# TensorE multiplies constants ahead of each chunk's first replication

### What is the reference?

```python
h = layernorm(x) * (1 + ca) + sa
# the mixer, for 8192 tokens, D = 128, N = 16
lifted  = tanh(relu(h @ Wl1 + bl1) @ Wl2 + bl2)
x_trans = relu(concat([h, lifted]) @ Wf1 + bf1) @ Wf2 + bf2
Bm, Cm  = x_trans @ W2 + b2, x_trans @ W3 + b3
delta   = softplus(x_trans @ W1 + b1)
dA      = exp(-celu(delta[..., None] * A))              # tokens x 128 x 16
h_new   = dA * state_init + x_trans[..., None] * (delta[..., None] * Bm[..., None, :])
x = x + ga * einsum('bln,bldn->bld', Cm, h_new)
h = layernorm(x) * (1 + cb) + sb
# the mixture of experts: each token goes to the best of 8
x = x + gb * (gelu(h @ W1[e] + b1[e]) @ W2[e] + b2[e]) * gate
```

### Which lines change?

A step `warm` is put into each chunk's turn, in slot -0.32, directly ahead of the first `reps` batch. It waits until the chunk before has done all its `arg` steps, and then does three fp32 matmuls of the 128 x 128 identity with 256 columns of constants into the first half of bank `ps_d[0]`. Nobody reads the result; the batch behind it overwrites the bank. No other engine's program is changed.

```diff
 TENSOR_SLOTS = dict(
-    reps=(-0.31, 3.5, 7.27, 8.44, 11.92, 13.68), ...
+    warm=-0.32, reps=(-0.31, 3.5, 7.27, 8.44, 11.92, 13.68), ...
...
+                def warm():
+
+                    e.wait_ge(arg_ready, NG * c.n)
+                    for _ in range(3):
+                        e.matmul(ps_d[0][:, 0:256], ident, consts[:, C_SEL:C_SEL + 256], start=True, stop=True)
+
                 def reps(batch):
                     if batch == BATCHES[0]:
                         e.wait_ge(delta_ready, c.n + 1)
...
                 return placed(
                     TENSOR_SLOTS,
...
-                    turn=turn, z1=z1, ...
+                    warm=warm, turn=turn, z1=z1, ...
```

More of the change, by code:

```diff
@@ L91 @@
 TENSOR_SLOTS = dict(
-    reps=(-0.31, 3.5, 7.27, 8.44, 11.92, 13.68), summed=(13.82, 15.34, 16.04, 18.43), turn=-31.4, z1=-28.72,
+    warm=-0.32, reps=(-0.31, 3.5, 7.27, 8.44, 11.92, 13.68), summed=(13.82, 15.34, 16.04, 18.43), turn=-31.4, z1=-28.72,
     z2=-28.27, z3=-19.36, z4=-17.72, z5=-17.41, zb=-8.05, zc=-13.79, s=-6.02, turn_h2=29.52, back_h2=31.05,
@@ L778, in chunk_steps @@
                     reps=[lambda b=b: reps(b) for b in BATCHES], summed=[lambda k=k: summed(k) for k in range(NK)],
-                    turn=turn, z1=z1, z2=z2, z3=z3, z4=z4, z5=z5, zb=zb, zc=zc, s=s, turn_h2=turn_h2, back_h2=back_h2, logits=logits,
+                    warm=warm, turn=turn, z1=z1, z2=z2, z3=z3, z4=z4, z5=z5, zb=zb, zc=zc, s=s, turn_h2=turn_h2, back_h2=back_h2, logits=logits,
                     ranks=ranks, turn_o=[lambda j=j: turn_o(j) for j in range(J)])
```

### Where does the old version spend its time?

The page is one execution under the profiler, slowest core; times in us unless marked ns, Lnnn a source line. Parts: engine busy times, 40 slices in busy tenths (PEclk is TensorE's granted clock), DMA queues, the critical chain, the costliest instruction groups (busy, mean ns, idle before and its releaser), DMA issues.

```text
span 752.6 us, 12891 instructions
## 1 busy us (share of the span) xinstructions
PE 621.4 (83%) x3444; PEld 335.2 (45%) x3444; DVE 514.1 (68%) x1535; ACT 505.1 (67%) x995; POOL 450.7 (60%) x268
## 2 busy tenths in 40 slices
PE   2667789889898898998989988897675499999994
PEld 2321234233442334333333433332224498999993
DVE  3786776686867767577685776866645466876683
ACT  1327778787787878778787787876641366666662
POOL 0004565686776866768776686776873145755573
PEclk9969979898797988979888798896765699999997
DMA  8900000010010100101011010110101535444440
GB/s 271 351 23 1 0 1 0 1 42 30 15 42 0 42 18 24 42 0 42 1 41 42 0 42 0 43 42 1 43 21 64 140 110 144 135 122 125 121 122 6
DMA packets 25309, 43.48 MB, mean 58 GB/s; under 512 B 5676, under 2 KB 17711, under 8 KB 25152
## 3 DMA queue, kind: packets, MB, share of 16 engines
q1 hardware_dynamic: 18880, 26.32, 12.0%
q0 software_dynamic: 6400, 16.82, 6.2%
HBM read 24.74 MB, written 18.91 MB: 58 GB/s over the span
## 4 chain that ended last, share of the span: by engine, by line
PE 64%; ACT 11%; DVE 9%; issue 8%; POOL 3%; DMA 3%; SPq 1%; DVEq 0%; ACTq 0%; POOLq 0%
PE ps_d L714 14%; PE ps L798 8%; PE ps_o L722 5%; PE ps L679 4%; PE ps L703 4%; ACT u L568 3%; DVE u L980 3%; PE ps L680 3%; ACT u L575 3%; PE ps L669 2%; PE ps L665 2%; PE ps L688 2%; DMA rows<-row,slot 2%; PE ps_o L808 2%; PE ps L808 2%
## 5 line engine op out<-in xcount | busy, mean ns | idle before, releaser
L1203 POOL TENSOR_TENSOR u<-u,crep 128x1024 f32<-128x1024 f32 x128 | 302.1, 2365 | 192.8 <-ACT u L575 191.0
L980 DVE SCALAR_TENSOR_TENSOR u<-ps_d,a_pos,u 128x512 f32<-128x512 f32 x256 | 181.1, 746 | 102.4 <-ACT u L568 101.1
L568 ACT ACTIVATE u<-ps_d,a_neg 128x512 f32<-128x512 f32 x256 | 160.1, 686 | 61.5 <-PE ps_d L714 60.3
L714 PE MATMUL ps_d<-delta,consts 32*128 32x512 f32 x512 | 132.7, 751 | 38.7 <-DVE u L980 38.5
L575 ACT ACTIVATE u<-u 128x1024 f32<-128x1024 f32 x128 | 135.4, 1058 | 9.0 <-DVE u L980 8.2
L1223 POOL DMA_INDIRECT out_dram<-u x72 | 84.7, 1176 | 72.9 <-DVE u L1187 46.4
L627 ACT ACTIVATE u<-ps,x_in 128x128 f32<-128x128 f32 x288 | 82.4, 369 | 50.5 <-PE ps L798 48.0
L798 PE MATMUL ps<-u,x_in 128*128 128x128 f32 x576 | 78.2, 280 | 7.8 <-issue 6.5
L714 PEld LDWEIGHTS ps_d<-delta,consts 32*128 32x128 f32 x512 | 34.6, 211 | 107.6 <-DVE u L980 72.1
L1214 POOL DMA_INDIRECT rows<-row,slot x64 | 63.8, 997 | 28.0 <-issue 16.4
L798 PEld LDWEIGHTS ps<-u,x_in 128*128 128x128 f32 x576 | 71.7, 196 | 8.9 <-issue 7.3
(11 more groups left out here) (175 smaller groups left out, 1028.9 us busy)
## 6 DMA issues: line engine op xcount, KB each, us to landing
u<-rows SPq DMA_DIRECT2D x72, 192.5 KB, 2.5
ffn<-ffn_W_dram SPq DMA_DIRECT2D x2, 2048.0 KB, 19.6
x_in<-x_dram SPq DMA_DIRECT2D x1, 3584.0 KB, 13.6
rows<-pad SPq DMA_DIRECT2D x8, 192.5 KB, 5.4
out_dram<-u POOLq DMA_INDIRECT x72, 2.9
rows<-row,slot POOLq DMA_INDIRECT x64, 2.8
consts<-consts_dram SPq DMA_DIRECT2D x1, 760.0 KB, 4.9
x_in<-x_dram SPq DMA_DIRECT2D x2, 256.0 KB, 3.4
```

The lines of the kernel that those rows point to most:

```text
L568: e.activation(u[:, k, qd, :], ps_d[BANK[i]][:, :], ACT.Exp, scale=a_neg[:, NK * qd + k:NK * qd + k + 1]).then_inc(e_ready, 1)
L714: e.matmul(ps_d[BANK[i]][:, :], sel[rows_of, i // NQ, :], delta[rows_of, c.q, :], start=True, stop=True).then_inc(rep_ready, 1)
L980: e.scalar_tensor_tensor(out=u[:, k, qd, :], in0=ps_d[BANK[i]][:, :], scalar=a_pos[:, g:g + 1], in1=u[:, k, qd, :], op0=ALU.mult, op1=ALU. ...
L1203: e.tensor_tensor(u[:, k, q0:q1, :], u[:, k, q0:q1, :], crep[:, c.q, :].unsqueeze(1).broadcast_to([P, q1 - q0, CH]), ALU.mult)\
```

### How long did it take before?

| | us |
|---|---|
| median of 3 runs | 751.85 |
| lowest to highest | 750.49 to 752.8 |
| the profiled execution | 755.04 |
| its span | 752.6 |
| TensorE matmuls busy | 621.4 (83%) |
| VectorE busy | 514.1 (68%) |
| ScalarE busy | 505.1 (67%) |
| GpSimd busy | 450.7 (60%) |

### What was predicted before the run?

TensorE was taken to set the pace in the chunk stage, with no idle time at the change. 751.85 us + 25.5 for the matmuls - 2.5 absorbed = about 775 us, range 764 to 783.

### Did it help?

Slower: a run takes 3.3% more time than it did.

| | before | after |
|---|---|---|
| median of 4 runs, us | 752.33 | 778.85 |
| lowest to highest, us | 750.49 to 753.69 | 776.83 to 780.48 |
| the profiled execution, us | 755.04 | 776.83 |
| its span, us | 752.6 | 775.0 |
| TensorE matmuls busy, us | 621.4 | 644.3 |

The kernel is slower: the ratio is 1.0331, with a 95% interval of 1.03 to 1.0363. The profiled execution of the kernel before, at 755.04 us, is longer than all of its four timed runs, and that of the changed kernel is the shortest of its four. The new step is L709; the replication is now L720 and the sums are L728.

What follows compares the result with a forecast made beforehand.

Steps and rivals of the forecast that it cites:

- No wait for delta: Ahead of the first replication in the chunk stage: TensorE has no idle time there, so the new matmuls fill no hole.
- 1.6 us a chunk, 25.5 us in all: Ahead of the first replication: three 256-column matmuls at about 0.53 us each delay what follows; sixteen chunks give 25.5 us.
- The later wait keeps its size: Before the fourth replication batch: TensorE's 1.8 us wait for VectorE starts from the third replication, also pushed back, so stays.
- "A few us either way" for the clock: After the later hole: the low clock stretch stays, with a few us either way over all chunks.
- "Some 2 to 3 us" taken back in the first chunk and the last two: First chunk and last two: longer waits for VectorE there absorb part of the added time, some 2 to 3 us.
- The sum: Whole kernel: 751.85 + 25.5 - 2.5 = about 775 us; chance of slower by over 0.3%: 0.91.
- The way to a faster kernel that it named: Later hole: added activity keeps the clock high, giving back 4 us a chunk; 725 to 740 us; chance of faster 0.06.

### Why was the prediction right, and which of its terms were not?

**The main cause.** The three matmuls take 1.49 us of TensorE in every chunk at a place where TensorE has no idle time, and 16 x 1.49 = 23.9 us is the bulk of the measured loss (752.33 to 778.85 us, ratio 1.0331, 1.03 to 1.0363). Two runs isolate it. With the same three matmuls moved into TensorE's 1.8 us wait before the fourth replication batch they added 0.18 us a turn directly, and the kernel took 754.17 us against 753.28 (ratio 0.9986, 0.9952 to 1.0019). With three matmuls as wide and in the same place, but each on 32 rows of the array so that they run at the same time, it took 755.22 us against 753.28. The cost follows the amount: one, two, three and six matmuls lengthened the stretch of the turn that holds them by 0.63, 1.06, 1.49 and 3.28 us on average (2.78 us with six in the turns where the clock stayed high in it), and with one and two the kernel took 760.76 and 769.39 us against 753.28 and 753.39.

**No wait for delta.** The prediction read from the timeline that TensorE doesn't wait for delta before the first replication. Right: the new matmuls follow the sum before them directly, and the replication starts 1.49 us later than it would.

**1.6 us a chunk, 25.5 us in all.** Right within a tenth, at 23.9 us: the prediction took the size from a 512-column matmul of the same kind (1.06 us), and the matmuls measured 1.49 us a chunk.

**The later wait keeps its size.** The prediction said that TensorE's wait before the fourth replication batch starts from the third, which is pushed back as well. Right: TensorE is still idle there for 1.81 us in nearly all turns, and up to the same step near the end of the stage such waits sum to 31.8 us after the change and 32.5 us before.

**"A few us either way" for the clock.** The prediction left the clock out of its sum, and in the trace it is 6.6 us. In this stage TensorE's clock drops to the low level (granted clock 0.50) after that 1.81 us wait. A turn is one round of TensorE's fixed order of steps, with one replication of a chunk in it; the part of it from the fourth replication batch to the product for delta holds the low stretch. Before, the low stretch was short in some turns and long in others, and that part of the turn took 14.70 us on average (14.0 to 15.7). After the change it took 15.63 us on average, and 15.5 to 15.7 us in ten turns out of ten. Over the twelve turns from the second on the trace shows 24.5 us more than before (379.4 to 403.9 us), of which 12 x 1.49 = 17.9 us are the matmuls and the other 6.6 us lie in that part. It is not a rule that added work does this: with six matmuls in place of three that part fell to 13.98 us on average, and the kernel took 783.04 us (ratio 1.0374). With three matmuls one replication batch later it was 14.92 us and 771.22 us. There it ran through 13.9, 15.0, 15.3 and 15.7 us again and again, a pattern of four turns. What sets the length of the low stretch in a turn is not shown; that it repeats so suggests that it depends on where the wait falls in a rhythm of the clock's own.

The Trainium skill (TensorE: Matmul & The Clock Gate, "What's actually happening") says that the window in which the chip looks at TensorE's activity is free-running and doesn't reset when a kernel starts. These patterns fit that, but no run here shows the window itself, nor why the turn of 34.1 us meets the long stretch each time.

**"Some 2 to 3 us" taken back in the first chunk and the last two.** Between the two traces it is 8.1 us, but most of that can't be put down to the change. Outside the twelve turns the changed kernel has four more of the new steps, 6.0 us, and its trace is 2.1 us shorter there all the same: 3.7 us are missing ahead of these turns and 4.4 us behind them.

Of the 3.7 us, 2.0 us are there before the first of the new matmuls of the chunk stage has run: TensorE's product for delta (L688), just ahead of it, starts at 55.53 us, and at 57.52 us in the kernel before. That is a difference in how the two executions began.

Of the 4.4 us, 3.7 us are two waits of TensorE. Before, ScalarE waited for a store to DRAM in the last turns (total us, times, longest; ScalarE's waits from 495 to 560 us of the kernel before):

```profile
ACT row L581 <- DMA rows<-row,slot: 3.9, 2, 2.0
```

and TensorE's waits behind it were 3.58 and 4.75 us. The same two steps before and after the change:

```profile
514.20 2.08 PE L714 MATMUL ps_d<-delta,consts 32*128 32x512 f32 x6 [3.58 <-DVE u L980]
543.75 2.08 PE L714 MATMUL ps_d<-delta,consts 32*128 32x512 f32 x6 [4.75 <-DVE u L980]
...
538.71 1.13 PE L720 MATMUL ps_d<-delta,consts 32*128 32x512 f32 x6 [1.81 <-DVE u L986]
566.13 2.08 PE L720 MATMUL ps_d<-delta,consts 32*128 32x512 f32 x6 [2.87 <-DVE u L986]
```

It is not shown that the change took these waits for the store away by being later. With the three matmuls on 32 rows each, a kernel whose span is within 1.8 us of the one before, ScalarE waited 0.4 us for the store in all. With the matmuls moved into the later wait (span 752.0 us) it was 0.4 us too, and with one, three and six matmuls at the place of the change nothing. The two long waits stand in the one trace of the kernel before, whose execution was longer than its four timed runs. Between the medians, which don't hang on one trace, what is taken back is 23.9 + 6.6 - 26.5 = 4.0 us if the clock's 6.6 us is typical. The term of 2 to 3 us was thus too small by 1 to 2 us rather than by 5 or 6, and where the rest of it arises is open.

**The sum.** The prediction added 25.5 for the matmuls and took off 2.5, 23 us in all; the medians are 26.5 us apart. Between the profiled spans (752.6 and 775.0 us) it is 23.9 + 6.6 - 8.1 = 22.4 us. The 6.6 and the 8.1 us are what is left in the turns and outside them when the matmuls are taken off, so that this sum must come out and proves nothing. The prediction's main term was right. That its total is as close as 4 us owes something to luck: the clock's 6.6 us, left at zero, are in part made up for by 1.6 us too many for the matmuls and by 1 to 2 us too few taken back.

**The way to a faster kernel that it named**, that activity keeps the clock high through the later wait, did not happen where the change stands. It happens if the same matmuls fill that wait: the mean granted clock rose from 0.861 to 0.909, and the stretch of the turn from the fourth replication batch to the product for delta fell by 1.66 us. The time was 754.17 us against 753.28 all the same. The prediction priced a low clock at 4 us a chunk. As TensorE's own time that was near for the long low stretches: from the fourth batch until it had to wait for x_trans TensorE took 10.1 us at the high clock and 14.8 us with the long low stretch (13.05 - 2.91 and 15.6 - 0.82). What was wrong is that the turn gets it all. TensorE's next wait, for ScalarE's x_trans, grows from 0.82 to 2.9 us, so that the turn gains only 1.0 to 2.6 us there (13.05 us at the high clock, 14.05 to 15.6 us otherwise), and the clock then falls in that wait, which costs 2.26 us more. In the trace x_trans is late because VectorE's normalisation of x meets GpSimd's multiply behind the faster TensorE and takes 3.27 us instead of 1.11. That the collision alone holds x_trans back was read from the trace and not tried by moving it away.

### What carries over to other kernels?

Before adding filler work to TensorE, look in the timeline for the idle time that it is to fill: a semaphore wait in the code is no idle time if the engine always comes later than the signal. Filler costs its full duration where there is none (1.49 us a turn here) and next to nothing directly where it fits into a wait (0.18 us), and if it can be split over row groups it costs about a third (0.43 us). To cut a periodic stage into stretches between fixed lines of the timeline and to compare their lengths tells a fixed cost from one that comes and goes with the clock. A higher granted clock is not yet time saved: see which wait grows in its place. And before a difference of a few us at the start or end of two traces is put down to a change, look for it in the trace of a third kernel.

### What did the runs show of the hardware that was not expected?

The low stretch of TensorE's clock after one and the same 1.81 us of idle time lengthened the stretch of the turn that holds it by different amounts (about 1.0, 1.8 and 2.6 us over the 13.05 us at the high clock). In the changed kernel, with turns of 34.1 us, it was always the longest; with the matmuls one batch later, with turns of 33.2 us on average, a pattern of four turns; with six matmuls in three of ten turns none at all.

Four fp32 VectorE operations of 128 x 128, SBUF to SBUF, took 3.27 us instead of 1.11 beside a GpSimd multiply that was recorded as starting 0.06 us after them; nearly all of the growth is in the first, 2.51 us instead of 0.34.
